# Layernorm statistics of the feed-forward input, computed inside the stages before instead of at its opening

**Profile.** One profiled execution on the slowest core, in us unless ns is written; L12 is line 12 of the kernel. 1 busy time (PEld: TensorE's weight loads), 2 busy tenths in 40 slices (PEclk: granted clock), 3 DMA queues, 4 the chain that ended last, 5 costly groups with the idle time before them and its releaser, 6 DMA issues. The chain is left out here.

```text
span 2248.1 us, 35874 instructions; the slowest of 8 cores (2240.7 to 2248.1 us)
## 1 busy us (share of the span) xinstructions
PE 1901.9 (85%) x12864; PEld 1043.3 (46%) x12864; DVE 794.4 (35%) x1669; ACT 871.6 (39%) x1528; POOL 160.1 (7%) x138
## 2 busy tenths in 40 slices
PE   2986888885789995999966988888858999789997
PEld 1443665664435442444423436656644444344443
DVE  6233556556222213121125125566562111321212
ACT  2213877875322212211113138788753111141111
POOL 0010001001101010000110000010000000100001
PEclk8997998998889997999986988988988999989999
DMA  8295000001756404121043100000005220122201
GB/s 205 38 144 101 2 1 2 1 2 20 160 141 134 110 38 150 57 75 57 19 136 51 38 20 1 2 1 2 2 27 162 75 76 19 61 71 75 75 20 56
DMA packets 84552, 136.52 MB, mean 61 GB/s; under 512 B 29088, under 2 KB 33184, under 8 KB 84384
## 3 DMA queue, kind: packets, MB, share of 16 engines
q1 hardware_dynamic: 67744, 106.97, 15.1%
q0 software_dynamic: 16640, 27.27, 8.8%
HBM read 121.63 MB, written 35.65 MB: 70 GB/s over the span
## 5 line engine op out<-in xcount | busy, mean ns | idle before, releaser
L589 ACT ACTIVATE att<-S 128x1024 bf16<-128x1024 f32 x512 | 518.2, 1021 | 114.2 <-PE S L510 112.7
L861 PE MATMUL psG<-x2T,wgT 128*128 128x512 bf16 x1536 | 367.4, 382 | 17.7 <-ACT hT L881 17.7
L872 PE MATMUL psU<-x2T,wuT 128*128 128x512 bf16 x1536 | 364.1, 380 | 0.0
L913 PE MATMUL psD<-wdT,hT 128*128 128x512 bf16 x1536 | 332.2, 379 | 5.8 <-PEq L57 5.8
L884 DVE TENSOR_TENSOR hT<-hT,psU 128x512 bf16<-128x512 bf16 x192 | 132.0, 688 | 528.9 <-PE psU L872 513.2
L881 ACT ACTIVATE hT<-psG 128x512 bf16<-128x512 f32 x192 | 114.5, 597 | 492.3 <-PE psG L861 492.3
L471 PE MATMUL O<-v,att 128*128 128x128 bf16 x4096 | 283.9, 229 | 0.0
L471 PEld LDWEIGHTS O<-v,att 128*128 128x128 bf16 x4096 | 247.8, 103 | 48.3 <-issue 48.3
L861 PEld LDWEIGHTS psG<-x2T,wgT 128*128 128x128 bf16 x1536 | 150.4, 99 | 196.1 <-issue 23.4
L913 PEld LDWEIGHTS psD<-wdT,hT 128*128 128x128 bf16 x1536 | 150.0, 98 | 187.9 <-issue 7.7
L872 PEld LDWEIGHTS psU<-x2T,wuT 128*128 128x128 bf16 x1536 | 150.7, 98 | 182.5 <-issue 2.2
(11 more groups left out here) (86 smaller groups left out, 1167.9 us busy)
## 6 DMA issues: line engine op xcount, KB each, us to landing
wgT<-wgT_scratch SPq DMA_DIRECT2D x36, 512.0 KB, 4.3
wuT<-wuT_scratch SPq DMA_DIRECT2D x36, 512.0 KB, 4.5
x_sb<-x SPq DMA_DIRECT2D x8, 2048.0 KB, 11.9
out<-x_sb SPq DMA_DIRECT2D x32, 512.0 KB, 2.7
wdT<-wdT_scratch SPq DMA_DIRECT2D x2, 6144.0 KB, 36.2
xn_stage<-wd POOLq DMA_DIRECT2D x24, 256.0 KB, 5.3
wdT_scratch<-wks SPq DMA_DIRECT2D x24, 256.0 KB, 5.7
wgst<-wg POOLq DMA_DIRECT2D x24, 256.0 KB, 6.3
```

The lines of the kernel that those rows point to most:

```text
L589: S.add("scalar", lambda sc, K=K, att_out=att_out, sl6=sl6, c=c: sc.activation(att_out, Sp[K % 2][:, :], AF.Exp, scale=0.125, accum_out=ac ...
L861: S.add("tensor", lambda tt, wsl=wsl, wcol=wcol, dt=dt, gsl=gsl, c2=c2: tt.matmul(psG[gsl][:, :], wgT_s[wsl][:, wcol + 128 * dt:wcol + 128 ...
L872: S.add("tensor", lambda tt, wsl=wsl, wcol=wcol, dt=dt, gsl=gsl, c2=c2: tt.matmul(psU[gsl][:, :], wuT_s[wsl][:, wcol + 128 * dt:wcol + 128 ...
L913: S.add("tensor", lambda tt, slot=slot, tau=tau, d2h=d2h, ht=ht, Sc=Sc: tt.matmul(psD[slot][tau][:, 512 * d2h:512 * (d2h + 1)], hT[:, 1024 ...
```

**Starting point.**

| what | before |
|---|---|
| time, median of 2 runs | 2309.76 us (2249.87 and 2369.65) |
| time of the profiled execution | 2250.24 us |
| its span, slowest core | 2248.1 us |
| TensorE (PE) busy | 1901.9 us, 85% |
| VectorE (DVE) busy | 794.4 us, 35% |
| ScalarE (ACT) busy | 871.6 us, 39% |
| GpSimd (POOL) busy | 160.1 us, 7% |
| mean granted TensorE clock of the 8 cores | 0.908 to 0.914 |

**Reference program.**

```python
# x: (16, 2048, 1024) float32, 8 heads, key size 64, hidden size 3072
x = x + layernorm(attention(layernorm(x), Mq, Mk, Mv))      # softmax over the queries' axis
x = x + layernorm(ffn(layernorm(x), w_gate, w_up, w_down))
# ffn: down(silu(x @ w_gate.T / 127) * (x @ w_up.T / 127)) / 127
# layernorm: (x - mean) / sqrt(var + 1e-5) over the last axis
```

**Patch.** The statistics move out of the opening of b1. Those of tiles 0 to 3 are now taken in a2 at the start of group 6, those of tiles 4 to 7 at the start of group 7, ahead of that group's first tile on VectorE; those of tiles 8 to 11 and 12 to 15 in b2 of the first half, behind the small layernorm operations of steps 1 and 2. The operations and their buffers stay the same. The opening of b1 keeps the rest of its layernorm.

```diff
+    b1_stats_last = {}
+    a2_add_bases = {}
+
+    def hoist_b1_stats(bb, HH, hf):
+        xab, xdb = a2_add_bases[bb]
+        last = None
+        for j in range(4 * hf, 4 * hf + 4):
+            t = 8 * HH + j
+            xw = (s_xadd, xab + t + 1) if t <= 13 else (s_xaddd, xdb + t - 13)
+            S.add("vector", lambda v, j=j, t=t: v.bn_stats(
+                bn1[:, 12 * j:12 * j + 6], x_sb[:, D * t:D * t + 512]),
+                waits=[xw])
+            last = S.add("vector", lambda v, j=j, t=t: v.bn_stats(
+                bn1[:, 12 * j + 6:12 * j + 12], x_sb[:, D * t + 512:D * t + 1024]),
+                inc=c_dve)
+        for j in range(4 * hf, 4 * hf + 4):
+            last = S.add("vector", lambda v, j=j: v.bn_aggr(
+                mvs[:, 2 * j:2 * j + 2], bn1[:, 12 * j:12 * j + 12]),
+                waits=[(c_dve, last)] if j == 4 * hf else [], inc=c_dve)
+        b1_stats_last[(bb, HH, hf)] = last
...
+        a2_add_bases[b] = (xadd_base, S.cnt[s_xaddd])
...
+            if g >= 6:
+                hoist_b1_stats(b, 0, g - 6)
             for t in range(3):
                 emit_tile_chain(t)
...
-            emit_bstats(0)
+            stats_last[0] = b1_stats_last[(b, H, 0)]
+            stats_last[1] = b1_stats_last[(b, H, 1)]
             emit_brstd(0)
-            emit_bstats(1)
             for j in range(4):
                 emit_bapply(j)
...
+                if H == 0 and Sc in (1, 2):
+                    hoist_b1_stats(b, 1, Sc - 1)
```

**Effect.** New time over old: 0.9916, so faster.

| | before | after |
|---|---|---|
| median time | 2251.53 us (8 runs) | 2231.6 us (10 runs) |
| profiled execution, its span | 2250.24 us, 2248.1 us | 2231.11 us, 2228.9 us |
| after / before | | 0.9916, 95% interval 0.9904 to 0.9928 |

The change saves 19.9 us, 0.8%, within the 2%. The higher of the two times in the earlier table belongs to a disturbed execution; the ratio leaves such executions out, and without them the two medians are 2251.0 and 2231.1 us.

The account below looks back on a forecast made before the run. The prediction took a serial chain with TensorE idle to set the pace at each gate/up opening; removing 4 x 5.48 = 21.9 us from 2250.2 us, added work hidden, gave 2228.3 us, range 2217 to 2243.

Parts of the forecast that it names:

- within the 2%: Whole kernel: the case that the time changes by no more than 2% either way, chance 0.95.
- The term of the sum: Four gate/up openings: the first set of statistics leaves the serial path, 4 x 5.48 = 21.9 us saved.
- The second four tiles worth nothing: Gate/up openings: removing their statistics from VectorE gains nothing, since ScalarE is the slower engine there.
- The new places free: Attention groups 6 and 7 and down block: the added statistics are hidden in VectorE's waits, costing nothing.
- the lag of the first tile: Attention group 7: statistics end near 502.0, 1.7 us late for the first tile, caught up before the tail.
- The strongest way to the other side: Groups 6 and 7: four tail delays of 5.5 us give back 22 us; with VectorE-GpSimd collision on x, near 2256 us.
- the assumption of the same granted clock behind the openings: Behind the gate/up openings: the granted clock stays the same, as TensorE is idle in them before and after.

**Why the prediction was right.**

**The main cause.** The change made the kernel 19.9 us faster (2251.53 to 2231.6 us) because the statistics of the first four tiles no longer stand between the barrier and the first transpose in the four gate/up openings. Such an opening is a serial layernorm: statistics on VectorE, 1/std and normalizing on ScalarE, transposes on TensorE, which has nothing else to do. TensorE's idle time ahead of the first transposes fell from 18.87, 21.69, 18.87 and 18.71 us to 13.46, 16.39, 13.46 and 13.31 us (medians of the cores), 21.5 us in sum. With the statistics of the first four tiles alone moved out of each opening the kernel took 2231.7 us, the whole gain; with those of the second four tiles alone moved it took 2250.2 us, none that can be measured. With two of the first four tiles' statistics back in each opening it took 2241.4 us, half-way.

**The term of the sum.** The forecast was four times 5.48 us, the stretch from the first statistics to the next operation in the first opening, 21.9 us in all. Measured were 5.41, 5.30, 5.41 and 5.40 us. In the first opening VectorE starts 0.39 us instead of 0.32 us behind the barrier, which is the difference of 0.07 us. That one opening could be multiplied by four holds because the chain is the same each time and nothing runs beside it that could take over the wait.

**The second four tiles worth nothing.** The forecast counted the removal of their statistics as nothing, since ScalarE is the slower engine there. That was right, and for the reason given. With these statistics left in the first opening, VectorE had the second four tiles' variance ready at 559.67 us, and ScalarE came to it at 560.81 us.

**The new places free.** The forecast put the added work in the attention and the down block at nothing. That was right but for tenths of a microsecond. In attention group 7 VectorE had waited 5.80 us for ScalarE ahead of the tail, the layernorm of the group before; the moved statistics take 5.29 us of it, the lag of the first tile is caught up, and the tail still waits for TensorE (0.46 us). With the statistics added in the new places and the openings as before, the kernel took 2251.7 us, and the attention and the down blocks kept their lengths (340.5 and 339.8 us; 83.04 us); only the idle time of the second opening grew, by 0.4 us. The strongest way to the other side, four delayed tails and a collision on x with GpSimd, near 2256 us, took place in neither part. In the down block two of GpSimd's additions took 4.66 us beside the moved statistics and 4.65 us without them. The Trainium skill's page "SBUF — State Buffer", section "Who interferes with whom", says that a VectorE instruction with at most one SBUF input, outside the two-port performance modes, does not contend with GpSimd; the trace agrees: bn_stats reads one tile, and its 0.68 us stayed 0.68 us under GpSimd's addition.

**What was off.** The forecast of 2228.3 us lies 3.3 us below the 2231.6 us measured. The baseline makes 1.3 us of this: the sum started from the profiled execution, 2250.2 us, and the median of before is 2251.5 us. The four steps fell short of 5.48 us by 0.4 us in all. The other 1.6 us is idle time that was saved and did not come out as time. The step that failed there, as far as the traces show it, is the assumption of the same granted clock behind the openings. Behind the third opening the 2.4 GHz level came back later on every core, and the stretch from the first gate to the last up matmul took 167.8 us where it took 166.8 (medians of the cores; 167.3 to 167.8 us against 166.3 to 167.1). Behind the fourth the same happened on four cores, which took 167.6 to 168.1 us where none had been above 166.8. Behind the first two openings the change lies inside the scatter of the cores, so the last tenths are not placed. All this is small beside the interval, which covers gains from 16.2 to 21.6 us; the forecast gain of 21.9 us lies just above it.

**What to carry to other kernels.**

Where a block opens with a serial chain across engines while the matmul engine is idle, look for the links whose inputs were complete in the block before, and move those into idle time of their own engine there; the gain is close to their length once for each opening (here 21.5 us of idle time saved gave 19.9 us). Move the link that the chain waits for first: its twin, which ran beside a slower engine, was worth nothing. Ahead of moving, add up in the receiving place the engine's waits for others, up to the next result that others wait for; if their sum outlasts the added work, the place is free. In the attention no single wait did, but the three together did (5.80 us against 5.29 us).

**What the runs showed of the hardware.**

After the change the clock came back later behind the third opening, and on half of the cores behind the fourth. Windows of core 7 (stretch: its length; busy us of TensorE, its weight loads, VectorE, ScalarE, GpSimd, each with its instructions; granted clock; DMA share and GB/s), in the third opening of the kernel before, transposes and then the first 6.8 us of the gate and up matmuls:

```profile
1686.50:1700.40 13.90, 6.59 (x54) 5.19 (x55) 7.59 (x19) 12.27 (x13) 0.00 (x0) 0.50 0.97 300
1700.40:1707.20 6.80, 6.65 (x34) 3.32 (x33) 1.15 (x2) 3.26 (x4) 0.00 (x0) 0.77 0.99 342
```

The same two windows after the change:

```profile
1669.70:1683.60 13.90, 7.02 (x56) 5.41 (x56) 2.42 (x6) 12.49 (x13) 0.00 (x0) 0.50 0.93 276
1683.60:1690.40 6.80, 6.65 (x28) 3.16 (x28) 0.71 (x2) 2.89 (x3) 0.00 (x0) 0.65 1.03 369
```

The transposes run at a granted 0.50, the 1.2 GHz level, in both: the 2.4 GHz level was lost in the idle stretch ahead of them, 18.87 us long before and 13.46 us after. In the next 6.8 us the mean granted clock is 0.77 before and 0.65 after, and 28 matmuls fall into the stretch where 34 did. On the eight cores the 2.4 GHz level came 1.2 to 2.3 us behind the first gate matmul before the change, and 3.3 to 3.8 us behind it after. The gate and up matmuls behind this opening take 167.8 us after and 166.8 us before (medians of the cores); with the statistics of the first four tiles alone moved they took 167.7 us too. Behind the fourth opening the level came 3.8 to 4.4 us after the first gate matmul on the four cores that took 167.6 to 168.1 us, and 0.6 to 1.0 us after it on the four others. What makes the level rise later was not tried.

What is left of the opening holds one more link that does no arithmetic: ScalarE loads its function table for 1.28 us only once vfix is there (551.21 us in the first opening). The Trainium skill's page "ScalarE activation tables: per-element evaluation and per-set limits", section "What a function is on this engine", gives 1283 ns for such a load; the trace agrees. Loading it ahead of the barrier was not tried.
